# Last row tile in column halves, slots in two alternating chains, expert numbers read between constant products, output base formed ahead

## Chip, core and metric

One core of a Trainium2 chip. The metric is the device time of one execution in microseconds (us). PE is TensorE, DVE is VectorE, ACT is ScalarE, POOL is GpSimd and SP is SyncE, which here only starts DMAs.

## The reference

Input: 1250 nodes with rows of 512 fp32 values, and 20000 edges (src, dst). Two residual layers:

```python
xn = layernorm(x)
x  = x + gnn(xn) + mix(xn)      # gnn: segment sum over edges, relu(. @ W1 + b1) @ W2 + b2; mix: linear attention, 8 heads
xf = layernorm(x)
scores = softmax(xf @ Wg + bg)  # 8 experts
e, sc  = argmax(scores), max(scores)
out = x + sc * (relu(xf @ W1[e] + b1[e]) @ W2[e] + b2[e])
```

Each row goes to one of eight experts with 256 hidden units.

## The kernel before

The rows are padded to 1280, ten tiles (T) of 128. A matrix operand is kept as a sum of two fp16 parts, high and low, so a product is three matmuls (`three`: high by high, high by low, low by high). ACT writes the high part of an operand, DVE the low part by subtraction. The order on every engine is written out by hand, one program per engine, tied by semaphores.

The first 235 us are normalization, edge counts, keys, values, queries, aggregation and the row tiles' sums. What the change touches begins with `rows_2(t)`: PE sums the GNN's second layer and the attention output of row tile t, and DVE adds the sum to the residual rows X (line 1320), takes mean and variance (L1322, L1324). ACT scales the row into the buffer qf (L918), PE transposes it (L603, four transposes of 128x128 into a PSUM bank), ACT copies the transposed tile to fp16 (L908), DVE subtracts for the low part (L1338), and PE computes the gate's logits (`gate`, L610). This is one row tile; earlier tiles are covered by the sums of the next ones. The tenth tile has nothing behind it.

Row statistics and gate logits are then finished in two groups, row tiles 0 to 4 and 5 to 9. For the second group DVE runs `inverse_2(1)` (from L1003; ACT's square root at L913 comes before it) and `route(1)`, which picks the expert of every row, PE counts the rows ahead of each row in its expert (`rank`, L622), and DVE turns counts into places: the number of 128-row tiles per expert (L1416), their running sum (`base`), the place of a row inside its expert plus 128 times its base (`picked`, L1379, L1381), tile and place in the tile (`tiles_of`, `slots`), and two comparison tables, slot_low and slot_tile, whose product with the row number (L1432) PE multiplies out (L657) into the list of rows of each of the ET = 17 expert tiles. POOL gathers those rows from DRAM (`gather`, L356, at most two in flight); SP had stored X there, two row tiles per DMA.

Meanwhile PE, ACT and DVE each load the expert numbers of the 17 tiles from SBUF into registers (`experts_of`, `reg_load`, L688 on PE). PE's loads are separated by constant products without use (`keep_busy`, L385), and PE multiplies out the probability of every place (L695, L696). An expert tile j then goes through

- ACT `rows_f` (L954): scale and shift of the gathered rows; PE `turn_f` (L665): four transposes
- ACT `turned_f` (L942) and DVE `turned_f` (L1460): high and low part
- PE `layer1` (24 matmuls), ACT `relu_f` (L949, two calls), DVE `relu_f` (L1468, L1470)
- PE `layer2` (6 matmuls), DVE `rows_out` (L1477: product plus bias row of the expert) and `rows_sum` (L1482: times the probability, plus the row), POOL's scatter to the output (L369).

PE's order in the loop is turn_f(j+2), layer1(j+1), layer2(j). DVE's is rows_out(j-1), turned_f(j+2), rows_sum(j-1), relu_f(j+1). A `settled()` is a wait for all operations of DVE marked with `step`.

Of the kernel before, what the change touches and what calls it, by code (L numbers as in the profile page):

```python
# [7 lines left out]
ALU = mybir.AluOpType  # L8
# [92 lines left out]
def build(nc, x, edges, edge_dst, edge_cols, wk, wq, wv, g1, g2, w1, w2, wg, rows, b2f, cols, cf, ch, out):  # L101
    ctx = ExitStack()
    with ctx:
# [123 lines left out]
        tile_h = sm(T // 2).bitcast(F16)  # L227
        low_h = sm(T).bitcast(F16).rearrange("p (t j) -> p t j", j=2)
        prob, prob_h, prob_l = sm(T), sm(T // 2).bitcast(F16), sm(T // 2).bitcast(F16)
        prob_s = sm(ET)  # L230
# [36 lines left out]
        scale_ok, scaled_ok = sems("scale_ok scaled_ok")  # L267
        hot_ok, rank_done, low_ok, tile_ok, prob_ok, prob_done, probs_in = sems("hot_ok rank_done low_ok tile_ok prob_ok prob_done probs_in")
# [46 lines left out]
        def _(sp):  # L315
# [60 lines left out]
        def _(pe):  # L376
# [221 lines left out]

            def turn_2(t):
# [50 lines left out]
            turn_2(T - 1)  # L650
# [62 lines left out]
        def _(act):  # L713
# [207 lines left out]
            for t in range(T):  # L921
                if t >= 1:
                    high_2(t - 1)
                scaled(t)
# [8 lines left out]
            root_2(1)  # L933
            high_2(T - 1)
# [47 lines left out]
        def _(dve):  # L982
# [335 lines left out]
            def rows_2(t):  # L1318
                dve.wait_ge(l_done, t + 1)
                dve.scalar_tensor_tensor(X[:, t, 0:D], ps[:, 5 + t % 2, :], HS, X[:, t, 0:D], ALU.mult, ALU.add).then_inc(l_free, 1)  # L1320
                dve.wait_ge(l_free, t + 1)
# [47 lines left out]
            def slots(a, b):  # L1369
                step(dve.scalar_tensor_tensor(low_h[:, a:b, :], slot[:, a:b].unsqueeze(2).to_broadcast([P, b - a, 2]), HALF,  # L1370
                                              tile_h[:, a:b].unsqueeze(2).to_broadcast([P, b - a, 2]), ALU.add, ALU.subtract))
                settled()
# [20 lines left out]
            for t in range(T):  # L1393
# [12 lines left out]
                if t == 7:  # L1406
# [3 lines left out]
                    slots(*GR[0])  # L1410
            low_2(T - 1)
# [5 lines left out]
            settled()  # L1417
            step(dve.scalar_tensor_tensor(tri_p, tiles.unsqueeze(1).to_broadcast([P, NE, NE]), ROUND,
# [129 lines left out]
```

## Time and profile before

| | |
|---|---|
| median of 3 runs | 318.83 us (318.81 to 319.21) |
| the profiled execution | 318.61 us |
| its span, first to last instruction | 316.8 us |
| busy PE / DVE / ACT / POOL | 289.8 / 238.7 / 168.8 / 37.2 us |
| mean granted clock of PE | 0.977 of 2.4 GHz |

The span is what the trace covers; 1.8 us of the profiled execution lie around it. Start times in the profile count from the start of the span. The end of a matmul is modelled. A bracket behind a row tells how long the engine was idle before it and what it waited for.

### The profile page before, as it was taken

The numbers are of one execution on the slowest core, as the hardware profiler recorded it, in microseconds if no ns is written. First come the engines' busy times: TensorE is split into PE (matmuls) and PEld (weight loads), VectorE is DVE, ScalarE is ACT, GpSimd is POOL, SyncE is SP. The second block draws the span as 40 slices with busy tenths as digits, with TensorE's granted clock in tenths as the row PEclk, the third lists the DMA queues.
The fourth block names the chain that finished last, engine by engine and source line by source line (L and its number), as shares of the span: only waits on it lengthen the run. The fifth ranks groups of instructions, "written<-read, shape, count | busy, mean of one in ns | idle before, by whom it ended". The sixth has DMA issues, their size and how long they took to land.

```text
span 316.8 us, 6194 instructions
## 1 busy us (share of the span) xinstructions
PE 289.8 (91%) x2285; PEld 178.4 (56%) x2285; DVE 238.7 (75%) x485; ACT 168.8 (53%) x343; POOL 37.2 (12%) x42
## 2 busy tenths in 40 slices
PE   7799998999899999999999999999881989999990
PEld 2355545666465559455555556666450468777760
DVE  3987496788888859787887885558977348888881
ACT  2346576577544343467667795445232165666520
POOL 2001000000000000000000000000000354666432
PEclk9999999999999999999999999999997699999997
DMA  7911342012200002122322342228612243444400
GB/s 261 327 52 36 103 132 70 34 36 64 68 0 2 1 2 77 57 69 74 124 69 73 126 134 66 68 66 298 248 67 56 72 130 98 130 138 151 155 31 0
DMA packets 17310, 29.84 MB, mean 94 GB/s; under 512 B 3628, under 2 KB 8108, under 8 KB 17153
## 3 DMA queue, kind: packets, MB, share of 16 engines
q1 hardware_dynamic: 13232, 20.92, 20.0%
q0 software_dynamic: 2800, 7.30, 7.5%
q10 hardware_dynamic: 1248, 1.22, 1.3%
q8 instruction: 19, 0.31, 0.4%
q14 instruction: 11, 0.08, 0.1%
HBM read 24.25 MB, written 7.09 MB: 99 GB/s over the span
## 4 chain that ended last, share of the span: by engine, by line
PE 72%; DVE 14%; ACT 6%; issue 3%; DMA 2%; POOL 1%; ACTq 0%; DVEq 0%; POOLq 0%
PE ps L379 16%; PE ps L381 16%; PE ps L380 16%; PE ps L519 13%; DVE zone L1029 3%; PE ps L438 3%; ACT zone L725 2%; PE ps L665 2%; DVE zone L1119 2%; DVE small L1147 2%; PE ps L508 1%; DMA one<-edge_dst 1%; DMA two<-token_rows,small 1%; PE ps L396 1%; PE ps L603 1%
## 5 line engine op out<-in xcount | busy, mean ns | idle before, releaser
L379 PE MATMUL ps<-zone 128*128 128x512 f16 (+2 forms) x168 | 61.8, 368 | 1.9 <-DVE zone L1029 1.1
L381 PE MATMUL ps<-zone 128*128 128x512 f16 (+2 forms) x168 | 61.8, 368 | 0.0
L380 PE MATMUL ps<-zone 128*128 128x512 f16 (+2 forms) x168 | 61.8, 368 | 0.0
L356 POOL DMA_INDIRECT two<-token_rows,small x17 | 17.2, 1014 | 231.8 <-DVE small L1439 222.4
L519 PE MATMUL ps<-one,two 128*128 128x420 f16 (+1 forms) x240 | 44.2, 340 | 0.0
L1029 DVE SCALAR_TENSOR_TENSOR zone<-stage,zone 128x1024 f16<-128x1024 f32 x26 | 31.7, 1220 | 6.1 <-ACT zone L725 6.0
L1119 DVE TENSOR_TENSOR zone<-csh,zone 128x1024 f16<-128x1024 f16 (+1 forms) x60 | 35.8, 647 | 0.0
L519 PEld LDWEIGHTS ps<-one,two 128*128 128x128 f16 x240 | 23.5, 98 | 19.3
L840 ACT ACTIVATE qf<-qf,small 128x64 f32<-128x64 f32 x80 | 20.2, 335 | 18.4 <-DVE small L1194 18.4
L725 ACT ACTIVATE zone<-stage 128x1024 f16<-128x1024 f32 x26 | 27.3, 1050 | 0.1
L381 PEld LDWEIGHTS ps<-zone 128*128 128x128 f16 x168 | 16.4, 98 | 17.9
L379 PEld LDWEIGHTS ps<-zone 128*128 128x128 f16 x168 | 16.4, 98 | 16.9 <-DVE zone L1029 1.6
L379 PE MATMUL ps<-one,zone 128*128 128x128 f16 x136 | 24.3, 220 | 1.5 <-DVE one L1460 1.5
L381 PE MATMUL ps<-one,zone 128*128 128x128 f16 x136 | 24.3, 220 | 0.0
L380 PE MATMUL ps<-one,zone 128*128 128x128 f16 x136 | 24.2, 219 | 0.0
L380 PEld LDWEIGHTS ps<-zone 128*128 128x128 f16 x168 | 16.4, 98 | 13.5
L369 POOL DMA_INDIRECT out<-stage,small x17 | 17.1, 1007 | 21.0 <-DVE stage L1482 13.7
L954 ACT ACTIVATE two<-two 128x512 f32<-128x512 f32 x17 | 13.8, 813 | 10.5 <-DMA two<-token_rows,small 10.5
L949 ACT ACTIVATE one<-ps,bias 128x128 f32<-128x128 f32 x34 | 10.6, 364 | 16.1 <-PE ps L381 16.1
L438 PEld LDWEIGHTS ps<-zone 128*128 128x128 f16 x240 | 13.9, 98 | 8.3 <-issue 3.9
L438 PE MATMUL ps<-zone 128*128 128x110 f16 x240 | 16.2, 212 | 2.6 <-DVE zone L1119 2.5
L1460 DVE TENSOR_TENSOR one<-ps,one 128x512 f16<-128x512 f32 x17 | 11.7, 691 | 6.5 <-ACT one L942 6.5
(191 smaller groups left out, 593.7 us busy)
## 6 DMA issues: line engine op xcount, KB each, us to landing
stage<-w SPq DMA_DIRECT2D x16, 512.0 KB, 3.9
token_rows<-X SPq DMA_DIRECT2D x5, 512.0 KB, 8.9
stage<-g SPq DMA_DIRECT2D x4, 512.0 KB, 4.8
one<-b2f SPq DMA_DIRECT2D x1, 2048.0 KB, 9.7
X<-x SPq DMA_DIRECT2D x1, 1024.0 KB
stage<-wk SPq DMA_DIRECT2D x2, 512.0 KB, 4.4
stage<-wv SPq DMA_DIRECT2D x2, 512.0 KB, 4.6
stage<-wq SPq DMA_DIRECT2D x2, 512.0 KB, 3.7
```

Source lines behind the costliest of these rows:

```text
L356: pool.indirect_dma_start(out=rb[:, j, :], out_offset=None, in_=token_rows, in_offset=bass.IndirectOffsetOnAxis(ap=token_i[:, j:j + 1], ax ...
L369: pool.indirect_dma_start(out=out, out_offset=bass.IndirectOffsetOnAxis(ap=token_i[:, j:j + 1], axis=0), in_=yf[:, j % YR, :], in_offset=N ...
L379: pe.matmul(o, lhs[0], rhs[0], start=start, stop=False)
L380: pe.matmul(o, lhs[0], rhs[1], start=False, stop=False)
L381: return pe.matmul(o, lhs[1], rhs[0], start=False, stop=stop)
L438: mm = pe.matmul(ps[:, AB + b, w * KEYS:(w + 1) * KEYS], ohb[:, c, :], ohk[:, c, :], start=(k == 0), stop=(k == WCH - 1))
L519: mm = pe.matmul(o, zz[:, a, s, m * P:(m + 1) * P], at[:, a, n0:n0 + n], start=(a == 0 and s == 0), stop=(a == T - 1 and s == 1))
L725: act.activation(LOADS[i][1], staged(i), ACT.Copy, scale=WS).then_inc(w_hi, 1)
L840: act.activation(qs[s][:, h * DH:(h + 1) * DH], qs[s][:, h * DH:(h + 1) * DH], ACT.Exp, bias=qmax[:, t % 2, h:h + 1]).then_inc(q_exp, 1)
L954: act.activation(xff[:, j % 2, :], rb[:, j, 0:D], ACT.Identity, bias=rb[:, j, D:D + 1], scale=rb[:, j, D + 1:D + 2]).then_inc(f_x, 1)
L1029: dve.scalar_tensor_tensor(LOADS[i][2], staged(i), WS, LOADS[i][1], ALU.mult, ALU.subtract).then_inc(w_lo, 1)
L1119: d = dve.tensor_tensor(o[:, b * GCH:(b + 1) * GCH, :].rearrange("p k (n j) -> p k n j", j=2), csh[:, H_IOTA:H_IOTA + n].rearrange("p (n j ...
```

## The change

Four edits. 1. The tenth row tile is added, scaled, transposed, copied and subtracted in two halves of 256 columns, each on semaphores of its own; the two halves use two PSUM banks. The square root of the second group stands on ACT between the copies of the two halves. 2. The place of a row in its expert is computed without the base (`lg`, `slot`, `hi_f`, `tile_h`), and the base of its expert beside it (`tri_p`, `base`, `oh`, `lmax`), the operations of the two chains taking turns, with one wait for each pair; the sum of both is `tile_b`. 3. PE's register loads 8 to 11 come ahead of the first tile's transposes and 12 to 16 between those of the first and the second, all with constant products; two constant products follow layer 1 of tile 0. ACT handles tile 0's transposed rows ahead of tile 1's rows. 4. `rows_base` computes bias row times probability plus row ahead of the product, and `rows_out` adds the product times probability/64 to it in one operation; a second row of probabilities, `prob_w`, is formed for it.

```diff
             for t in range(0, T, 2):
-                sp.wait_ge(l_free, t + 2)
+                sp.wait_ge(l_free, min(t + 2, T - 1))
+                if t == T - 2:
+                    sp.wait_ge(l_half, 2)
...
+            def turn_last():
+                for h in range(2):
+                    pe.wait_ge(tr_free, T_F + T - 2 + h)
+                    pe.wait_ge(scaled_half, h + 1)
+                    for k in (2 * h, 2 * h + 1):
+                        mm = pe.transpose(ps[:, TB + 1 - h, k * P:(k + 1) * P], qf[:, 2, k * P:(k + 1) * P], ident)
+                    mm.then_inc(turn_half, 1)
...
             def gate(t):
-                pe.wait_ge(tr_free, T_F + t + 1)
+                pe.wait_ge(tr_free, T_F + min(t + 1, T - 1))
                 for k in range(K4):
+                    if t == T - 1 and k % 2 == 0:
+                        pe.wait_ge(low_half, k // 2 + 1)
...
             gate(T - 2)
-            turn_2(T - 1)
+            turn_last()
             gate(T - 1)
...
             mm.then_inc(prob_done, 1)
+            experts += experts_of(range(8, 12), 1)
             turn_f(0, 0)
-            experts += experts_of(range(8, 12), 1)
+            experts += experts_of(range(12, ET), 1)
             turn_f(1, 1)
             pe.wait_ge(w_lo, W_ALL)
-            experts += experts_of(range(12, ET), 0)
             layer1(0, 0, experts[0])
+            keep_busy(2)
...
-            root_2(1)
-            high_2(T - 1)
+            act.wait_ge(tr_done, T_F + T - 1)
+            for h in range(2):
+                c = slice(h * D // 2, (h + 1) * D // 2)
+                act.wait_ge(l_half, h + 1)
+                act.activation(qf[:, 2, c], X[:, T - 1, c], ACT.Copy, scale=row_scale[:, T - 1:T]).then_inc(scaled_half, 1)
+            act.wait_ge(gate_done, T - 2)
+            for h in range(2):
+                act.wait_ge(turn_half, h + 1)
+                act.activation(xg[(T - 1) % 2][0][:, 2 * h:2 * h + 2, :],
+                               ps[:, TB + 1 - h, h * D // 2:(h + 1) * D // 2].rearrange("p (k n) -> p k n", k=2), ACT.Copy).then_inc(high_half, 1)
+                if h == 0:
+                    root_2(1)
...
             rows_f(0)
+            turned_f(0, 0)
             rows_f(1)
-            turned_f(0, 0)
+            turned_f(1, 1)
             rows_f(2)
-            turned_f(1, 1)
...
+                    for h in range(2):
+                        c = slice(h * D // 2, (h + 1) * D // 2)
+                        dve.scalar_tensor_tensor(X[:, t, c], ps[:, 5 + t % 2, c], HS, X[:, t, c], ALU.mult, ALU.add).then_inc(l_half, 1)
+                    dve.wait_ge(l_half, 2)
...
-            low_2(T - 1)
+            for h in range(2):
+                dve.wait_ge(high_half, h + 1)
+                dve.tensor_tensor(xg[(T - 1) % 2][1][:, 2 * h:2 * h + 2, :],
+                                  ps[:, TB + 1 - h, h * D // 2:(h + 1) * D // 2].rearrange("p (k n) -> p k n", k=2),
+                                  xg[(T - 1) % 2][0][:, 2 * h:2 * h + 2, :], ALU.subtract).then_inc(low_half, 1)
             inverse_2(1)
             route(1)
 
             dve.wait_ge(rank_done, 2)
             step(dve.tensor_scalar(tiles, ps[:, PB + 3, 0:NE], 1 / P, ROUND, ALU.mult, ALU.add))
             settled()
+            step(dve.tensor_tensor(lg, ps[:, AB, 0:T * NE].rearrange("p (t e) -> p t e", t=T), ohh, ALU.mult))
+            settled()
             step(dve.scalar_tensor_tensor(tri_p, tiles.unsqueeze(1).to_broadcast([P, NE, NE]), ROUND,
                                           cst[:, C_TRI:C_TRI + NE * NE].rearrange("p (a b) -> p a b", a=NE), ALU.subtract, ALU.mult))
+            step(dve.tensor_reduce(slot, lg, AX.X, ALU.add))
             settled()
             step(dve.tensor_reduce(base, tri_p, AX.X, ALU.add))
+            step(dve.tensor_scalar(hi_f, slot, 1 / P, ROUND, ALU.mult, ALU.add))
             settled()
-            step(dve.scalar_tensor_tensor(rk, base.unsqueeze(1).to_broadcast([P, T, NE]), float(P),
-                                          ps[:, AB, 0:T * NE].rearrange("p (t e) -> p t e", t=T), ALU.mult, ALU.add))
+            step(dve.scalar_tensor_tensor(oh, base.unsqueeze(1).to_broadcast([P, T, NE]), float(P), ohh, ALU.mult, ALU.mult))
+            step(dve.tensor_scalar(tile_h, hi_f, ROUND, float(P), ALU.subtract, ALU.mult))
             settled()
-            picked(T, rk)
-            tiles_of(T)
+            step(dve.tensor_reduce(lmax, oh, AX.X, ALU.add))
+            a, b = GR[1]
+            step(dve.scalar_tensor_tensor(low_h[:, a:b, :], slot[:, a:b].unsqueeze(2).to_broadcast([P, b - a, 2]), HALF,
+                                          tile_h[:, a:b].unsqueeze(2).to_broadcast([P, b - a, 2]), ALU.add, ALU.subtract))
+            settled()
+            step(dve.tensor_tensor(tile_b, tile_h, lmax, ALU.add))
+            places(a, b)
+            settled()
             step(dve.tensor_tensor(slot_tile, csh[:, H_TILE:H_TILE + ET].unsqueeze(1).to_broadcast([P, T, ET]),
-                                   tile_h.unsqueeze(2).to_broadcast([P, T, ET]), ALU.is_equal))
-            slots(*GR[1])
+                                   tile_b.unsqueeze(2).to_broadcast([P, T, ET]), ALU.is_equal))
...
-            def rows_out(j, e):
+            def rows_base(j, e):
                 y = yf[:, j % YR, :]
                 if j >= YR:
                     dve.wait_ge(out_done[j % YR], 16 * (j // YR))
-                dve.wait_ge(f_y, j + 1)
-                dve.scalar_tensor_tensor(y, ps[:, PB + j % 2, :], 1 / WS, b2b[:, bass.ds(e * D, D)], ALU.mult, ALU.add).then_inc(f_yb, 1)
-
-            def rows_sum(j):
+                dve.scalar_tensor_tensor(y, b2b[:, bass.ds(e * D, D)], prob_s[:, j:j + 1], rb[:, j, 0:D], ALU.mult, ALU.add).then_inc(f_yb, 1)
+
+            def rows_out(j):
                 y = yf[:, j % YR, :]
                 dve.wait_ge(f_yb, j + 1)
-                dve.scalar_tensor_tensor(y, y, prob_s[:, j:j + 1], rb[:, j, 0:D], ALU.mult, ALU.add).then_inc(f_out, 1)
+                dve.wait_ge(f_y, j + 1)
+                dve.scalar_tensor_tensor(y, ps[:, PB + j % 2, :], prob_w[:, j:j + 1], y, ALU.mult, ALU.add).then_inc(f_out, 1)
...
+            dve.tensor_scalar(prob_w, ps[:, PB + 1, 0:ET], 1 / WS, None, ALU.mult).then_inc(probs_in, 1)
...
                 if j >= 1:
-                    rows_out(j - 1, experts[j - 1])
+                    rows_out(j - 1)
                 if j + 2 < ET:
                     turned_f(j + 2, j % 2)
-                if j >= 1:
-                    rows_sum(j - 1)
+                if j < ET:
+                    rows_base(j, experts[j])
```

## Rows read from the trace of the kernel before

**Rows 1.** The page, part 4: the chain that ended last, shares of the span.

```profile
PE 72%; DVE 14%; ACT 6%; issue 3%; DMA 2%; POOL 1%; ACTq 0%; DVEq 0%; POOLq 0%
```

**Rows 2.** Windows: busy us of each engine, then PEclk (granted clock), DMA share, GB/s.

```profile
240.50:241.00 0.50, 0.00 (x0) 0.00 (x0) 0.43 (x4) 0.00 (x0) 0.00 (x0) 0.80 0.00 0
...
251.00:251.50 0.50, 0.50 (x4) 0.25 (x3) 0.00 (x0) 0.50 (x1) 0.00 (x0) 0.96 0.70 271
```

**Rows 3.** DVE's timeline, last row tile: start, duration, engine, line, operation [idle before].

```profile
235.73 0.69 DVE L1320 SCALAR_TENSOR_TENSOR X<-ps,X 128x512 f32<-128x512 f32 x1 [0.20 <-PE ps L381]
...
238.55 0.69 DVE L1338 TENSOR_TENSOR qf<-ps,qf 128x512 f16<-128x512 f32 x1 [0.98 <-ACT qf L908]
239.16 0.18 DVE L1003 RECIPROCAL small<-small 128x5 f32<-128x5 f32 x1
```

**Rows 4.** ACT's timeline of the same stretch.

```profile
236.46 0.72 ACT L918 ACTIVATE qf<-X,small 128x512 f32<-128x512 f32 x1 [1.65 <-DVE X L1320]
237.60 0.21 ACT L913 ACTIVATE small<-small 128x5 f32<-128x5 f32 x1 [0.43 <-DVE small L1328]
237.92 0.60 ACT L908 ACTIVATE qf<-ps 128x512 f16<-128x512 f32 x1
```

**Rows 5.** PE's timeline of the same stretch: the four transposes of the last row tile.

```profile
237.23 0.66 PE L603 MATMUL ps<-cst,qf 128*128 128x128 f32 x4 [1.28 <-ACT qf L918]
```

**Rows 6.** Groups by form: line, operation, shapes, count | busy us, mean ns | idle before.

```profile
L796 ACT ACTIVATE one<-ps 128x256 f16<-128x256 f32 x4 | 1.5, 374 | 0.0
...
L1127 DVE SCALAR_TENSOR_TENSOR one<-ps,one 128x256 f16<-128x256 f32 x4 | 1.7, 418 | 0.0
```

**Rows 7.** DVE's timeline from the tile counts to the product with the row numbers.

```profile
242.79 0.17 DVE L1416 TENSOR_SCALAR small<-ps 128x8 f32<-128x8 f32 x1 [0.53 <-PE ps L622]
...
243.50 0.24 DVE L1423 SCALAR_TENSOR_TENSOR small<-small,ps 128x80 f32<-128x80 f32 x1
...
245.00 0.16 DVE L1370 SCALAR_TENSOR_TENSOR small<-small 128x10 f16<-128x10 f32 x1
245.19 0.49 DVE L1374 TENSOR_TENSOR stage<-csh,small 128x640 f16<-128x640 f16 x1
245.60 0.33 DVE L1432 TENSOR_TENSOR stage<-stage,csh 128x170 f16<-128x170 f16 x1
```

**Rows 8.** Line 688, PE's register loads, in two windows: duration ns min/median/max, starts.

```profile
L688 PEldq TENSOR_LOAD <-small x4: 295/296/307, 251.8 to 252.9; - x4
...
L688 PEldq TENSOR_LOAD <-small x5: 297/302/304, 253.6 to 255.1; - x5
```

**Rows 9.** PE's timeline around the probabilities and the first transposes.

```profile
246.27 5.52 PE L385 MATMUL ps<-ctxt 128*128 128x512 f16 x14
...
252.14 0.63 PE L665 MATMUL ps<-cst,two 128*128 128x128 f32 x4
252.61 1.05 PE L385 MATMUL ps<-ctxt 128*128 128x512 f16 x4
```

**Rows 10.** The chain from the gather to layer 1 of tile 1: start, us, what.

```profile
252.71 0.81 ACT two L954
...
254.84 0.87 issue
255.72 0.23 PE ps L379
...
257.90 0.44 PE ps L665 x4
...
259.97 0.28 PE ps L379
```

**Rows 11.** Timeline of the end of the kernel, DVE and POOL.

```profile
309.10 0.69 DVE L1477 SCALAR_TENSOR_TENSOR stage<-ps,one 128x512 f32<-128x512 f32 x1 [0.43 <-PE ps L381]
...
309.83 0.75 DVE L1482 SCALAR_TENSOR_TENSOR stage<-stage,small,two 128x512 f32<-128x512 f32 x1
311.37 0.97 POOL L369 DMA_INDIRECT out<-stage,small  x1 [0.94 <-DVE stage L1482]
```

More of the change, by code:

```diff
@@ L226, in build @@
         lmax, lsum, lpick, slot, hi_f = sm(T), sm(T), sm(T), sm(T), sm(T)
-        tile_h = sm(T // 2).bitcast(F16)
+        tile_h, tile_b = sm(T // 2).bitcast(F16), sm(T // 2).bitcast(F16)
         low_h = sm(T).bitcast(F16).rearrange("p (t j) -> p t j", j=2)
         prob, prob_h, prob_l = sm(T), sm(T // 2).bitcast(F16), sm(T // 2).bitcast(F16)
-        prob_s = sm(ET)
+        prob_s, prob_w = sm(ET), sm(ET)
         token_h = csh[:, H_TOK:H_TOK + T]
@@ L923, in _ @@
                     high_2(t - 1)
-                scaled(t)
+                if t < T - 1:
+                    scaled(t)
                 if t < K4:
@@ L1319, in rows_2 @@
                 dve.wait_ge(l_done, t + 1)
-                dve.scalar_tensor_tensor(X[:, t, 0:D], ps[:, 5 + t % 2, :], HS, X[:, t, 0:D], ALU.mult, ALU.add).then_inc(l_free, 1)
-                dve.wait_ge(l_free, t + 1)
+                if t < T - 1:
+                    dve.scalar_tensor_tensor(X[:, t, 0:D], ps[:, 5 + t % 2, :], HS, X[:, t, 0:D], ALU.mult, ALU.add).then_inc(l_free, 1)
+                    dve.wait_ge(l_free, t + 1)
+                else:
+                    for h in range(2):
+                        c = slice(h * D // 2, (h + 1) * D // 2)
+                        dve.scalar_tensor_tensor(X[:, t, c], ps[:, 5 + t % 2, c], HS, X[:, t, c], ALU.mult, ALU.add).then_inc(l_half, 1)
+                    dve.wait_ge(l_half, 2)
                 dve.bn_stats(stats[:, t, :], X[:, t, 0:D]).then_inc(l2_stat, 1)
@@ L1367, in route, with places @@
                 dve.tensor_tensor(ohh[:, a:b, :], oh[:, a:b, :], lpick[:, a:b].unsqueeze(2).to_broadcast(bge), ALU.is_equal).then_inc(hot_ok, 1)
[L1369 to L1372, printed above, removed]
+            def places(a, b):
                 pairs = [P, b - a, P // 2, 2]
@@ L1417, in _ @@
             settled()
+            step(dve.tensor_tensor(lg, ps[:, AB, 0:T * NE].rearrange("p (t e) -> p t e", t=T), ohh, ALU.mult))
+            settled()
             step(dve.scalar_tensor_tensor(tri_p, tiles.unsqueeze(1).to_broadcast([P, NE, NE]), ROUND,
                                           cst[:, C_TRI:C_TRI + NE * NE].rearrange("p (a b) -> p a b", a=NE), ALU.subtract, ALU.mult))
+            step(dve.tensor_reduce(slot, lg, AX.X, ALU.add))
             settled()
             step(dve.tensor_reduce(base, tri_p, AX.X, ALU.add))
+            step(dve.tensor_scalar(hi_f, slot, 1 / P, ROUND, ALU.mult, ALU.add))
             settled()
-            step(dve.scalar_tensor_tensor(rk, base.unsqueeze(1).to_broadcast([P, T, NE]), float(P),
-                                          ps[:, AB, 0:T * NE].rearrange("p (t e) -> p t e", t=T), ALU.mult, ALU.add))
+            step(dve.scalar_tensor_tensor(oh, base.unsqueeze(1).to_broadcast([P, T, NE]), float(P), ohh, ALU.mult, ALU.mult))
+            step(dve.tensor_scalar(tile_h, hi_f, ROUND, float(P), ALU.subtract, ALU.mult))
             settled()
-            picked(T, rk)
-            tiles_of(T)
+            step(dve.tensor_reduce(lmax, oh, AX.X, ALU.add))
+            a, b = GR[1]
+            step(dve.scalar_tensor_tensor(low_h[:, a:b, :], slot[:, a:b].unsqueeze(2).to_broadcast([P, b - a, 2]), HALF,
+                                          tile_h[:, a:b].unsqueeze(2).to_broadcast([P, b - a, 2]), ALU.add, ALU.subtract))
+            settled()
+            step(dve.tensor_tensor(tile_b, tile_h, lmax, ALU.add))
+            places(a, b)
+            settled()
             step(dve.tensor_tensor(slot_tile, csh[:, H_TILE:H_TILE + ET].unsqueeze(1).to_broadcast([P, T, ET]),
-                                   tile_h.unsqueeze(2).to_broadcast([P, T, ET]), ALU.is_equal))
-            slots(*GR[1])
+                                   tile_b.unsqueeze(2).to_broadcast([P, T, ET]), ALU.is_equal))
             settled()
@@ L1494, in _ @@
             dve.tensor_copy(prob_s, ps[:, PB + 1, 0:ET]).then_inc(probs_in, 1)
-            dve.wait_ge(probs_in, 1)
+            dve.tensor_scalar(prob_w, ps[:, PB + 1, 0:ET], 1 / WS, None, ALU.mult).then_inc(probs_in, 1)
+            dve.wait_ge(probs_in, 2)
             dve.wait_ge(b2f_in, 16)
```

3 lines of the change are left out of this document (2 added, 1 removed).

## The prediction

> **What bounds the kernel now.** I read the chain that ended last first: PE work makes up 72% of it, DVE 14%, ACT 6% [rows 1]. So I looked for the stretches where the chain leaves PE, since every part of the change sits in one of them. From 235.7 us, when the last row tile's output is complete, to 255.7 us, when the first expert matmul starts, PE has nothing to compute on the chain but short pieces; the chain hops DVE, ACT, PE, ACT, DVE, then runs down DVE's small operations, then the gather of rows, then the first tiles' preparation. The second place is the end: behind PE's last matmul DVE works twice on the last tile, then POOL scatters it. In between, 17 expert tiles run on a full PE. A microsecond cut from either place is a microsecond of the kernel, unless something else is late there. The granted clock is at half from 240.8 to about 251.0 us [rows 2].
>
> **Part 1, the last row tile in column halves.** Before: the add on DVE starts at 235.73 and takes 0.69 [rows 3], ACT scales from 236.46 for 0.72, PE's four transposes start at 237.23 and take 0.66 [rows 5], ACT's copy is from 237.92 for 0.60 [rows 4], DVE's subtraction from 238.55, and the next DVE operation (the inverse's first) starts at 239.16, 0.61 later [rows 3]. The hop between two engines is 0.03 to 0.05 throughout. That is 3.43 us from 235.73 to 239.16.
> After, with the half shapes: 256 columns cost 0.42 on DVE and 0.37 on ACT [rows 6], so 0.22 less than ACT's 0.60 for 512; I take ACT's scaling, 0.72 for 512, as 0.50. An independent DVE operation starts about 0.08 before the profiled end of the one in front (239.16 against 238.55 + 0.69), and I let ACT do the same.
> DVE halves: 235.73 to 236.15 and 236.07 to 236.49, so all that follows on DVE in this tile (statistics, variance) is 0.07 late. ACT scales 236.19 to 236.69 and 236.61 to 237.11. Two transposes take 0.66 less two steps of 0.11, 0.44: 236.74 to 237.18 and 237.16 to 237.60. ACT's first copy 237.22 to 237.59. Then the square root, which waits for the variance: 237.60 before [rows 4], 237.67 now, 0.21 long. The second copy starts at 237.80 to 237.91, so ends at 238.17 to 238.28. DVE's first subtraction lies under the square root; the second starts at 238.20 to 238.31, and the inverse 0.34 later, at 238.54 to 238.65. Gain 0.51 to 0.62; I take 0.57. From there to the tile counts at 242.79 nothing changes. The gate's matmuls of the last two column blocks are done some 0.3 behind the second subtraction, under the inverse, as before. SP's store of the last rows waits 0.07 longer and is not on the chain, since the gathers wait for the row numbers some 10 us later.
> Floor of the gain if neither engine overlaps: four extra starts of 0.08, so 0.25. Ceiling 0.65.
>
> **Part 2, two alternating chains on DVE.** Before, the stretch from the tile counts at 242.79 to the end of the row-number product at 245.60 + 0.33 is 3.14 us with 12 operations [rows 7]. After it is 14. In the rows, a dependent operation starts 0.03 after its predecessor's end (245.00 + 0.16 to 245.19) and an independent one 0.08 before it (245.19 + 0.49 to 245.60). Durations by width: 0.17 for 8 or 10 columns, 0.24 for 80, 0.22 for 64, 0.49 and 0.33 as now. In order, start to start: tile counts 0.20, product 0.27, triangle 0.15, slot sum 0.27, base sum 0.14, rounding 0.20, base product 0.16, tile 0.21, base pick 0.16, low 0.19, tile with base 0.09, places 0.41, slot_tile 0.37, slot_token 0.33. Sum 3.15. The two extra operations cost what the hidden gaps give, and slot_tile to slot_token, which had two operations between them, is now exposed. I take 0; bounds 0.2 gained (gaps smaller behind the second chain) and 0.66 lost (no overlap at all: durations 3.41 and 13 gaps of 0.03 make 3.80).
> The Trainium skill says of this ("VectorE: DVE Perf Modes", Rules for kernel authors) that a flush happens behind every operation regardless, and that one should minimize the number of operations and not the semaphores. By it the 14 operations cost 3.80, not 3.15. The trace disagrees where it shows an independent pair: the start-to-start of 0.41 for a 0.49 operation.
>
> **Part 3, expert numbers and constant products.** PE's queue executes one register load in 0.30 us [rows 8]; spacing is 0.37 to 0.38 (four from 251.8 to 252.9, five from 253.6 to 255.1). Before, the last five came behind the second tile's transposes: they ended near 255.4, DVE's operand was ready at 254.84, and layer 1 began at 255.72, 0.87 later [rows 10]. That gap is what the edit removes. But the four loads, 4 x 0.38 + 0.15 = 1.7, now come ahead of the first tile's transposes, and five, 2.0, between them and the second's.
> New times, all on the old clock (subtract 0.57 afterwards). The 20 probability matmuls leave PE at 252.14, where the transposes began [rows 9]; four constant products of 0.22 (1.05 less the 0.16 that the last runs past its step, by four) lie behind them, so the transposes start at 253.0 if the loads run ahead in the queue, and at 253.4 if they start only at 251.8 as now. ACT no longer holds the copy of tile 0 behind the rows of tile 1: transposes 0.63, copy 0.04 + 0.52, scaling of tile 1's rows 0.81 [rows 10] + 0.04, tile 1's transposes 0.44: 2.48. The five loads take about as long, 2.0 to 2.1 + 0.44, in parallel. Layer 1 starts at 255.5 to 255.9 against 255.72. I take 255.7, a gain of nothing: the 0.87 is spent on the four loads that came ahead. Bounds: 0.3 gained, 0.4 lost.
> The Trainium skill ("Advanced Engine Details and Errata", Engine Queue Depths) gives TensorE a queue of 64. By that the 40 instructions of the 20 products would not stop the loads behind them, which favours 255.5.
> keep_busy(2) behind layer 1 of tile 0 is 0.44 of PE. But layer 1 of tile 0 is slow, 255.72 to 257.90, and tile 1's, from 257.90 + 0.44 to 259.97, is 1.63 [rows 10], which I read as PE waiting for its queue; there the products partly fill a hole. I take 0.1 lost; bounds 0 and 0.44. ACT is not late for tile 2: it scales its rows behind the copy of tile 1, so 0.04 + 0.52 + 0.81 after tile 1's transposes, under the 2 us of tile 0's layer 1. DVE now forms the base of tile 0 ahead of tile 1's hidden units, which come 0.7 later for it; between a tile's layer 1 and layer 2 PE runs another tile's layer 2, transposes and layer 1, over 2 us (six 512-column matmuls at 0.22, 0.44, and a layer 1), and that covers it.
>
> **Part 4, output base ahead.** One DVE operation of 0.75 and its hop leave the end: the last product starts at 309.10, the addition of rows at 309.83 and the scatter at 311.37 [rows 11]. Now the product itself ends the tile: 0.73 + 0.02 to 0.05 saved, and about 0.1 of register work in front of it may go with it. I take 0.79. The base operation is of the same size and takes the place of the old sum in each of the 17 turns of the loop, so DVE's load stays; it lies under PE's last layer. POOL is free: the scatter of the tile before moves ahead by the same. Bounds 0.7 and 0.9. The second row of probabilities (one 0.17 operation) is hidden under the gather.
>
> **The sum.** 0.57 + 0 - 0 - 0.1 + 0.79 = 1.26. The profiled execution, 318.61 with span 316.8, becomes 317.35; the median lies 0.22 above it, so 318.83 - 1.26 = 317.6.
>
> **The rivals.**
> A, as summed: 317.6, own range 317.2 to 318.0. Chance 0.55.
> B, the expert stage eats the front's gain: four loads ahead of the first transposes are not covered, or keep_busy costs in full. 0.57 - 0.4 - 0.3 + 0.79 = 0.66, 318.2. For it: the loads are serial and 0.38 each. Against: PE still has 0.9 of constant products to run behind 252.14. Chance 0.17, half of it within 0.2%.
> C, more is gained: loads run far ahead and layer 1 starts from the data, front 0.62, +0.3 and tail 0.9: 1.8, 317.0. Chance 0.10.
> D, DVE's independent operations don't overlap with waits between: 1.26 - 0.66 = 0.6, 318.2. This is the rule above. Against: rows 7. Chance 0.06, half within 0.2%.
> E, the front's gain and the tail's are both met by something late behind them (the gathers' landing, POOL's closing work): 318.8. The gathers follow the row numbers at once, and nothing else waits. Chance 0.05.
> F, slower: the clock. PE sits at half clock until 251.0 [rows 2] after a steady run from 246.3 [rows 9]. If, with the run moved ahead, the rise comes late, all PE work behind 255.1 takes twice its time, half a microsecond lost for each one. It decides from 257.7 on (2.5 us x 0.5 = 1.26); a rise at 261.3 would cost 3.1 and give 320.7. Against: PE is busier ahead of the rise, not less. Chance 0.07.
>
> **How the numbers follow.** 0.2% is 0.64 us, about what a measurement of this kernel can tell from no change. Faster: 0.55 + 0.10 + 0.08 + 0.03 = 0.76. Within: 0.09 + 0.03 + 0.05 = 0.17. Slower: 0.07. The range 317.0 to 318.5 holds A, B, D and the near half of C and leaves out E and F.
>
> **What the profile after would show.** Right: the inverse on DVE about 2.86 after the first half add, not 3.43; 3.15 between the tile counts and the last product; five loads between the first two transposes, and layer 1 starting within 0.2 of its last operand; one DVE operation between PE's last matmul and the scatter; half clock for about 10 us. Wrong: the square root or an ACT half on the chain, longer than 0.5; loads holding the transposes of tile 0 beyond 252.9; a larger step per expert tile than now.

## The result

The changed kernel took 316.79 us (median of 5, 316.47 to 317.62) against 318.91 us (median of 5, 318.81 to 319.38): ratio 0.9935, 95% interval 0.9918 to 0.9951, 2.1 us faster. Forecast were 317.6 and a range from 317.0; the direction was right, the gain was larger than the range allowed. A second set of the changed kernel (c_after, below) gave 317.31 (6 executions) against 319.50, ratio 0.9925 (0.9908 to 0.9943). That time lies inside the forecast range, but its gain of 2.2 is again well above the 1.26 that was forecast.

The page of the changed kernel: its span, the granted clock in forty slices, and the shares of the chain.

```profile
span 314.4 us, 6223 instructions
...
PEclk9999999999999999999999999999996699999997
...
PE 75%; DVE 13%; ACT 6%; issue 2%; DMA 1%; POOL 0%; ACTq 0%; POOLq 0%; DVEq 0%
```

The chain is PE's for 75% and not 72% [rows 1]. That is about 236 us and not 228, more than anything the change saved, so the chain runs over other rows and its shares don't measure the gain. The span is 2.4 shorter; 0.35 of that is there before anything of the change runs: DVE's add of the last row tile starts at 235.38, not 235.73, and all of DVE from its first reduction on is that much ahead. That part is chance: in the changed kernel's second profile the add starts at 235.70. So times are read from that add here ("after the add"). It answers to [rows 3]; DVE's timeline, then ACT's [rows 4]:

```profile
235.38 0.76 DVE L1351 SCALAR_TENSOR_TENSOR X<-ps,X 128x256 f32<-128x256 f32 x2 [0.20 <-PE ps L384]
...
237.48 0.79 DVE L1445 TENSOR_TENSOR qf<-ps,qf 128x256 f16<-128x256 f32 x2 [0.19 <-ACT qf L956]
238.19 0.18 DVE L1028 RECIPROCAL small<-small 128x5 f32<-128x5 f32 x1
```

```profile
235.90 0.91 ACT L952 ACTIVATE qf<-X,small 128x256 f32<-128x256 f32 x2 [1.44 <-DVE X L1351]
237.06 0.38 ACT L956 ACTIVATE qf<-ps 128x256 f16<-128x256 f32 x1 [0.25 <-PE ps L607]
237.34 0.20 ACT L927 ACTIVATE small<-small 128x5 f32<-128x5 f32 x1
237.44 0.38 ACT L956 ACTIVATE qf<-ps 128x256 f16<-128x256 f32 x1
```

From the add to the inverse (L1028) it is 2.81 us, where it was 3.43. The square root is followed 0.10 later by the second copy: it costs the path nothing. DVE's two chains, the tile counts and the last three operations [rows 7]:

```profile
241.81 0.17 DVE L1452 TENSOR_SCALAR small<-ps 128x8 f32<-128x8 f32 x1 [0.53 <-PE ps L635]
...
243.83 0.48 DVE L1402 TENSOR_TENSOR stage<-csh,small 128x640 f16<-128x640 f16 x1
244.23 0.33 DVE L1474 TENSOR_TENSOR stage<-csh,small 128x170 f16<-128x170 f16 x1
244.59 0.34 DVE L1477 TENSOR_TENSOR stage<-stage,csh 128x170 f16<-128x170 f16 x1
```

14 operations from 241.81 to 244.59 + 0.34 are 3.12 us; 12 took 3.14. PE around the first expert tile [rows 9], and its loads in two windows [rows 8]:

```profile
250.58 1.43 PE L388 MATMUL ps<-ctxt 128*128 128x512 f16 x4
251.85 0.61 PE L678 MATMUL ps<-cst,two 128*128 128x128 f32 x4
252.31 1.83 PE L388 MATMUL ps<-ctxt 128*128 128x512 f16 x5
253.97 0.62 PE L678 MATMUL ps<-cst,two 128*128 128x128 f32 x4
254.43 0.22 PE L382 MATMUL ps<-one,zone 128*128 128x128 f16 x1
```

```profile
L701 PEldq TENSOR_LOAD <-small x4: 295/298/310, 250.1 to 251.3; - x4
...
L701 PEldq TENSOR_LOAD <-small x5: 297/298/302, 251.8 to 253.4; - x5
```

Layer 1 starts 19.05 after the add; it was 255.72 - 235.73 = 19.99 [rows 3, 10]. So it starts 0.94 earlier, 0.62 of it by part 1. The gap of 0.87 has gone, and both groups of loads stand ahead of transposes. The end, DVE and POOL [rows 11]:

```profile
307.49 0.75 DVE L1527 SCALAR_TENSOR_TENSOR stage<-ps,small,stage 128x512 f32<-128x512 f32 x1 [0.39 <-PE ps L384]
309.03 0.97 POOL L372 DMA_INDIRECT out<-stage,small  x1 [0.84 <-DVE stage L1527]
```

From DVE's product to POOL's scatter 1.54 us, where it was 311.37 - 309.10 = 2.27; and the product starts 0.11 nearer to PE's last matmul, as the expert's register work moved to the base operation (by the code, the bias row's address). Together 0.84.

### The profile page after: what moved, and what is told of

Its sections match the earlier page's. It is cut to its first block, busy times and chain, and to the rows that moved or that the text cites. A ratio compares the mean times of both kernels' runs of the same rounds, so it can differ in the third digit from the quotient of the medians.

```text
span 314.4 us, 6223 instructions
## 1 busy us (share of the span) xinstructions
PE 291.6 (93%) x2292; PEld 178.9 (57%) x2292; DVE 239.5 (76%) x490; ACT 168.7 (54%) x345; POOL 41.5 (13%) x42
## 4 chain that ended last, share of the span: by engine, by line
PE 75%; DVE 13%; ACT 6%; issue 2%; DMA 1%; POOL 0%; ACTq 0%; POOLq 0%; DVEq 0%
PE ps L382 16%; PE ps L384 16%; PE ps L383 16%; PE ps L522 13%; DVE zone L1054 3%; PE ps L441 3%; PE ps L388 3%; PE ps L678 2%; ACT zone L739 2%; DVE zone L1144 2%; DVE small L1172 2%; PE ps L511 1%; PE ps L399 1%; DMA one<-edge_dst 1%; PE ps L614 1%
## 5 line engine op out<-in xcount | busy, mean ns | idle before, releaser
L522 PEld LDWEIGHTS ps<-one,two 128*128 128x128 f16 x240 | 23.5, 98 | 19.3
L384 PEld LDWEIGHTS ps<-zone 128*128 128x128 f16 x168 | 16.4, 98 | 17.9
L383 PEld LDWEIGHTS ps<-zone 128*128 128x128 f16 x168 | 16.4, 98 | 13.5
L384 PE MATMUL ps<-one,zone 128*128 128x128 f16 x136 | 24.0, 219 | 0.0
L382 PE MATMUL ps<-one,zone 128*128 128x128 f16 x136 | 24.0, 219 | 0.0
L383 PE MATMUL ps<-one,zone 128*128 128x128 f16 x136 | 23.9, 219 | 0.0
L372 POOL DMA_INDIRECT out<-stage,small x17 | 21.4, 1257 | 15.4 <-DVE stage L1527 12.3
L441 PE MATMUL ps<-zone 128*128 128x110 f16 x240 | 16.2, 212 | 2.6 <-DVE zone L1144 2.4
L388 PE MATMUL ps<-ctxt 128*128 128x512 f16 x50 | 17.2, 484 | 1.4 <-POOL ctxt L347 1.3
```

Source lines behind the costliest of these rows:

```text
L372: pool.indirect_dma_start(out=out, out_offset=bass.IndirectOffsetOnAxis(ap=token_i[:, j:j + 1], axis=0), in_=yf[:, j % YR, :], in_offset=N ...
L382: pe.matmul(o, lhs[0], rhs[0], start=start, stop=False)
L383: pe.matmul(o, lhs[0], rhs[1], start=False, stop=False)
L384: return pe.matmul(o, lhs[1], rhs[0], start=False, stop=stop)
L388: pe.matmul(ps[:, bank, :], ctxt[0][:, 0, :], ctxt[0].rearrange("p k n -> p (k n)"), start=True, stop=True)
L441: mm = pe.matmul(ps[:, AB + b, w * KEYS:(w + 1) * KEYS], ohb[:, c, :], ohk[:, c, :], start=(k == 0), stop=(k == WCH - 1))
```

## The experiments

**Each part undone by itself, from the changed kernel.** Part 1:

```diff
-            turn_last()
+            turn_2(T - 1)
...
+            root_2(1)
+            high_2(T - 1)
...
+            low_2(T - 1)
```

> The changed kernel with the tenth row tile in one piece again; the other three parts stay. Theory M (each part gives what the two traces show): the step from DVE's add of the last row tile to the inverse is 3.43 us again, 0.62 more than the 2.81 of the changed kernel, and the time is 0.6 above it, so 1.5 below the kernel before. Theory N (the surplus over the prediction came from the halves' neighbourhood, for example the gate or the square root): more than 0.9 is lost with this part alone.

Measured: 317.50, ratio to the kernel before 0.9940 (0.9923 to 0.9956), which is 0.2 to 0.7 above the changed kernel's two sets. DVE's timeline:

```profile
235.86 0.69 DVE L1330 SCALAR_TENSOR_TENSOR X<-ps,X 128x512 f32<-128x512 f32 x1 [0.20 <-PE ps L382]
...
239.29 0.18 DVE L1013 RECIPROCAL small<-small 128x5 f32<-128x5 f32 x1
```

3.43 us again. The halves give 0.62 there.

Part 2: `picked`, `tiles_of` on one chain again.

> The changed kernel with base, place and tile in one chain of 12 dependent operations again. Theory M: from the tile counts to the end of the product with the row numbers 3.14 us instead of 3.12, and where places is computed ahead of the last product rather than first, at most 0.1 apart; the time is that of the changed kernel within 0.2. Rival: the two chains are where the surplus lies, and the time is 0.4 or more longer.

Measured: 317.61 (0.9947, 0.9932 to 0.9962). The stretch is 3.15 and not 3.11 to 3.12: 0.04 by the trace. The median is 0.3 to 0.8 longer all the same, the rival's number, for a reason that this stretch doesn't show; w_u2 below repeats the run with the clock kept up.

Part 3:

```diff
-            experts += experts_of(range(8, 12), 1)
             turn_f(0, 0)
-            experts += experts_of(range(12, ET), 1)
+            experts += experts_of(range(8, 12), 1)
             turn_f(1, 1)
             pe.wait_ge(w_lo, W_ALL)
+            experts += experts_of(range(12, ET), 0)
             layer1(0, 0, experts[0])
-            keep_busy(2)
```

> The changed kernel with PE's register loads, ACT's order of tile 0 and 1, and no constant products behind layer 1, as before the change. Theory M (the expert stage gives 0.45, 0.28 until layer 1 and 0.17 behind it): layer 1 starts 0.87 us behind DVE's operand again, and the time is 0.45 above the changed kernel. Theory N (as predicted: the four loads ahead of the first transposes eat it, and the constant products cost 0.1): the time is 0.1 below the changed kernel or the same.

Measured: 317.85 (0.9950, 0.9932 to 0.9968): 0.5 to 1.1 lost, not gained, though the intervals of the two kernels overlap. And its trace had something new: from 255.7 to 259.1 the clock was at half again. Of its six executions the three with a mean granted clock of 0.975 or 0.976 took 317.99 to 318.43, the three with 0.979 took 317.18 to 317.70.

Part 4: `rows_out` and `rows_sum` as before.

> The changed kernel with product plus bias row and then probability plus row, two operations on DVE for each tile, again. Theory M: two operations stand behind PE's last matmul, POOL's last scatter starts 0.83 later relative to it, and the time is 0.8 above the changed kernel, with the same step of 3.07 per expert tile. Rival: the loop gains too (one wait fewer for each tile), and more than 1.1 is lost.

Measured: 318.47 (0.9967, 0.9952 to 0.9983). The end of its timeline:

```profile
308.97 0.69 DVE L1522 SCALAR_TENSOR_TENSOR stage<-ps,one 128x512 f32<-128x512 f32 x1 [0.43 <-PE ps L384]
...
309.69 0.75 DVE L1527 SCALAR_TENSOR_TENSOR stage<-stage,small,two 128x512 f32<-128x512 f32 x1
311.24 0.97 POOL L372 DMA_INDIRECT out<-stage,small  x1 [0.94 <-DVE stage L1527]
```

2.27 from product to scatter again. The median lost 1.2 to 1.7, more than 0.84. That is the rival's number, but not its reason: from tile 3's to tile 16's transposes both kernels take 39.93 us, so the loop didn't change. And layer 1 started at 20.01 after the add, 0.96 later than in the changed kernel, though nothing in front of it differs. What differs is the moment at which the granted clock came back from half to full (its return): 15.4 after the add here, 13.5 there.

**The clock's return.** Both kernels once more:

> The changed kernel once more, a second profile. In the six executions profiled so far the granted clock came back to full between 13.0 and 15.4 us after DVE's add of the last row tile, and that moment is not tied to anything PE did. Theory K (the clock's return sets when the constant products leave PE, and with them the register loads queued behind): layer 1 starts 19.0 after the add where the clock returns at 13.5, and up to 20.0 where it returns at 15.4. Rival: layer 1 starts at 19.05 whatever the clock does.

> The kernel before once more, a second profile, on the same chip as the changed one. Theory K: the order before depends on the clock's return too; layer 1 starts 19.99 after the add with a return at 15.3, and up to 0.7 earlier with one at 13. The time of the changed kernel is 1.5 to 2.1 less. Rival: 19.99 whatever the clock does.

c_after: 317.31 (0.9925, 0.9908 to 0.9943). c_before: 319.04, ratio to its own repetitions 0.9986 (0.9974 to 0.9998), so two sets of one kernel can differ by 0.1%. c_after is 1.7 below c_before and 2.2 below those repetitions. Windows of c_after (busy us by engine, then PEclk):

```profile
248.00:250.00 2.00, 2.00 (x6) 0.76 (x5) 0.00 (x0) 0.00 (x0) 1.00 (x1) 0.50 0.53 136
250.00:252.00 2.00, 2.00 (x27) 1.02 (x24) 0.23 (x2) 0.82 (x1) 1.00 (x1) 0.85 0.43 128
```

and of the changed kernel's first profile:

```profile
248.00:250.00 2.00, 2.00 (x8) 0.79 (x7) 0.00 (x0) 0.12 (x1) 0.86 (x1) 0.77 0.62 167
```

Read from such windows and the timelines of PE, in us after DVE's add, for the kernels with the new order (u1_whole_tile and b_part3, with their whole last tile, less 0.63):

| | clock back | first of loads 8 to 11 | transposes of tile 0 | layer 1 |
|---|---|---|---|---|
| no_kb2 | 12.5 | 14.25 | 15.95 | 18.54 |
| changed kernel | 13.5 | 14.77 | 16.47 | 19.05 |
| u1_whole_tile | 13.5 | 14.75 | 16.45 | 19.13 |
| u2_one_chain | 14.4 | 15.20 | 16.91 | 19.57 |
| c_after | 14.9 | 15.45 | 17.30 | 19.88 |
| b_part3 | 15.1 | 15.53 | 17.39 | 20.01 |
| u4_two_at_end | 15.4 | 15.70 | 17.40 | 20.01 |

The later the clock returns, the longer the 14 constant products ahead of the probabilities run at 0.43 each and not 0.22, the longer PE's queue is full, and the later the loads behind it start; layer 1 follows the transposes by 2.6 to 2.7 in each. The table alone only shows that these times move together; warm_front and short_train below test it. The Trainium skill ("TensorE: Matmul & The Clock Gate", What's actually happening) says that the gate watches activity on a clock of its own that doesn't start with the kernel. The traces fit that: the return moves over 2.9 us while PE does the same thing, and so does the fall ahead of it, 3.3 to 5.7 us after the add.

c_before, with the order before, is another case, and there Theory K failed. Its chain, ACT's scaling of tile 1's rows, and two windows:

```profile
254.89 0.93 issue
255.81 0.23 PE ps L379
```

```profile
252.75 0.81 ACT L954 ACTIVATE two<-two 128x512 f32<-128x512 f32 x1 [1.03 <-DMA two<-token_rows,small]
```

```profile
252.00:256.00 4.00, 2.46 (x15) 1.16 (x13) 0.69 (x1) 2.17 (x4) 1.77 (x3) 1.00 0.44 120
256.00:260.00 4.00, 4.00 (x41) 3.89 (x40) 1.38 (x3) 1.80 (x5) 2.03 (x3) 0.57 0.44 130
```

The return was early (13.6), yet layer 1 started at 20.18: there it follows tile 1's transposes by 2.2 (2.1 in the first profile), five loads, and those follow the landing of tile 1's rows. That holds in all five profiles with the order before: layer 1 starts 3.0 to 3.1 us after ACT begins to scale tile 1's rows (252.71 to 255.72 in [rows 10], 252.75 to 255.81 here; b_fill, w_before and u3_old_order likewise), whether the clock returned at 13.0, at 15.7, or never fell there. And PE, with 2.46 us of work in 4, is granted half the clock from 256.1 to 259.5, in full work. From layer 1 to the transposes of tile 3 that took 6.12 us where the first profile has 5.45 and the changed kernel 5.28. Such a second fall seems to be the rule rather than the exception. Only profiles show it directly, but a mean clock of every execution is on record: of 81 executions of the kernel before in five sets, 62 had a mean granted clock of 0.975 or less and a median of 319.6, 19 had more and a median of 318.8. c_before's profile (0.973) belongs to the first, the profile that the prediction read (0.977) to the second. The mean is a rough mark: it also moves with the length of the other stretches at half clock.

The clock kept up through the front (warm_front):

```diff
+            pe.wait_ge(l_free, T - 1)
+            keep_busy(4, PB + 1)
             turn_last()
+            keep_busy(2, PB + 1)
             gate(T - 1)
+            keep_busy(10, PB + 1)
             rank(1)
+            keep_busy(13, PB + 1)
```

> The changed kernel with 29 further constant products on PE in its gaps behind the last row tile (4, 2, 10 and 13, each group shorter than its gap), so that the clock doesn't fall there. Theory K: the constant products between the first loads then take 0.22 each, the register loads start as soon as the sequencer reaches them, and layer 1 starts at 18.9 to 19.1 after the add in each execution; the time is 0 to 0.5 below the changed kernel of the same call. Rival: the clock has no part in it, and the products only cost; the time is the same or longer.

Measured: 316.05, and the four executions lie between 316.02 and 316.07; ratio 0.9892 (0.9875 to 0.9909). That is 1.3 below c_after, more than the 0 to 0.5 expected. The clock did not fall until PE's work was done. PE's timeline (its add starts at 235.70):

```profile
251.59 0.61 PE L683 MATMUL ps<-cst,two 128*128 128x128 f32 x4
...
254.19 0.22 PE L382 MATMUL ps<-one,zone 128*128 128x128 f16 x1
```

Layer 1 at 18.49, 0.4 earlier than Theory K had it, loads from 14.13: this is the floor of the table. And the other way to it, fewer products in the queue (short_train):

```diff
             mm.then_inc(inv_done, 1)
-            keep_busy(6)
+            keep_busy(2)
```

> The changed kernel with 2 in place of 6 constant products behind the product with the row numbers, so 0.9 to 1.7 us less on PE ahead of the probabilities. Theory K: PE's queue no longer holds the loads, and with any return of the clock layer 1 starts at 18.9 to 19.1 after the add. Rival: less work on PE keeps the clock down longer and layer 1 or the first expert tiles run at half clock; 1 us or more is lost.

Measured: 316.34 (316.10 to 316.57), 0.9903 (0.9888 to 0.9917), layer 1 at 18.51 with a return at 13.3. Its rival, a clock kept down, did not come. The mechanism of Theory K holds both ways, though its 18.9 to 19.1 was too late: whichever of clock or queue is taken out, layer 1 sits at 18.5.

**What part 3 gains.** The gap of the kernel before filled, nothing else (b_fill):

```diff
-            experts += experts_of(range(12, ET), 0)
+            experts += experts_of(range(12, ET), 1)
```

> The kernel before with one constant product behind each of PE's last five register loads; nothing else. Theory F (PE's empty 1.5 us between the second tile's transposes and layer 1 makes the clock fall a second time in many executions, and part 3 gains because it fills that gap): no execution shows a second fall, no mean clock below 0.976, layer 1 starts where it did, and the median is 0.4 to 0.7 below the kernel before. Rival (part 3's surplus is the earlier start of layer 1 alone): the time stays within 0.2.

Measured (b_fill): 319.12 against 319.44, ratio 0.9995 (0.9980 to 1.0010). Its profile has no second fall, and executions with a mean clock of 0.975 or less were 2 in 12 and not 3 in 4, which speaks for the gap as what lets the clock fall. The gain isn't shown: the interval runs from 0.6 faster to 0.3 slower, so it holds both none and most of the 0.4 to 0.7 expected. Its layer 1 started at 20.32, as tile 1's rows landed late (ACT scales them from 17.27 after the add, in the first profile from 16.98), not because of the filler. Three of its executions without a low clock took 319.6 to 320.6, so the second fall is not the only thing that makes an execution long.

Part 3 alone (b_part3):

> The kernel before with part 3 alone: the loads ahead of and between the transposes with their constant products, two behind layer 1, and ACT's new order. Theory F: no second fall, and 0.5 to 1.0 below the kernel before; from layer 1 of tile 0 to the transposes of tile 3 it is 5.27 us and not 5.45. The prediction's step: plus or minus 0.1.

Measured (b_part3): 318.53, 0.9976 (0.9964 to 0.9988), 0.4 to 1.2 us faster than the kernel before; 5.25 from layer 1 to tile 3's transposes and no second fall in the profile, as expected. Three of its twelve executions have a mean clock of 0.975 or less, two of them among its fastest (317.83 and 318.14).

Without the two products (no_kb2):

> The changed kernel without the two constant products behind layer 1 of tile 0. Theory Q (there PE waits for its queue, so the products cost nothing, and they give the queue time to fill): from layer 1 of tile 0 to the transposes of tile 3 5.27 us as with them, or up to 5.45. Rival (they cost PE what they take, 0.1 to 0.44): 4.83 to 5.17, and the time falls by as much.

Measured (no_kb2): 317.19 (0.9940, 0.9922 to 0.9958), the changed kernel's time. Layer 1 of tile 0 takes 1.77 us to tile 2's transposes and those take 3.44 to tile 3's, 5.21 together; with the products it is 2.21 and 3.07, 5.28. So the products cost 0.44 where they stand and give 0.37 back behind, 0.07 in all. The kernel before has 2.01 and 3.44: what part 3 shortens is layer 1 of tile 0, by 0.24. Now that the loads stand ahead of the transposes, its matmuls can gather in PE's queue; that this is the reason is argued, not shown.

**Level ground.** With the clock kept up, executions of the new order vary less, and each part is measured against warm_front's 316.05. (w_before, w_part3, w_u1 and w_u4 ran on another chip than warm_front; the kernel before took 319.22 there and 319.50 here, so differences to warm_front are good to some 0.3.) The front's four `keep_busy` calls are the same (3 in place of 2 where the last tile is whole). First the kernel before (w_before):

> The kernel before with 30 constant products in PE's gaps behind the last row tile, so that the clock stays up there. Theory K: its executions agree within 0.1 unless the clock falls in the gap ahead of layer 1; layer 1 starts 19.3 to 19.5 after the add. If the gap still lets the clock fall in many executions (theory F), the time is 318.3 to 318.6, else 317.8.

Measured (w_before): 319.64 (318.55 to 322.28, 12 executions), 1.0010 (0.9985 to 1.0035), and layer 1 at 20.89, not 19.3 to 19.5: tile 1's rows landed late, and layer 1 is 3.0 behind them as always in this order. Level it is not: in the profiled execution the clock fell at 256.1, and 8 of 12 have a mean clock of 0.990 or less (318.9 to 322.3); the four others gave 318.55 to 319.08. Keeping the clock up in front does not help the old order.

With part 3 (w_part3):

> The same with part 3 alone. With both grounds levelled, part 3 is worth what its order gives: layer 1 at 19.1 after the add (18.49 + 0.63), 5.26 on to the transposes of tile 3 where it was 5.45, so 0.4 below the kernel above, or 1.2 if that one lost to a fall. The prediction's step: 0.1 above it.

Measured (w_part3): 317.81, 0.9945 (0.9924 to 0.9966): 1.8 below w_before, and 0.8 below the middle of its four executions with the high clock. Layer 1 at 19.30, 0.2 late, as tile 1's rows landed only at 17.9 after the add. The 0.8 is part 3's worth without the clock. It is of the size of the 0.87 in [rows 10], but no trace shows that it is the same time.

Parts 1, 4 and 2 undone (w_u1, w_u4, w_u2):

> The changed kernel with the clock kept up and the tenth row tile in one piece. The changed kernel with the clock kept up took 316.05. Part 1 is worth 0.63: 316.68. Rival (the halves' gain lies under PE's loads): 316.1 to 316.3.

> The changed kernel with the clock kept up and two DVE operations for each tile's output, as before. Part 4 is worth 0.84: 316.89. Rival (something behind the last scatter covers part of it): under 316.7.

> The changed kernel with the clock kept up and the single chain. Part 2 is worth 0.04: 316.05 to 316.15. Rival: 0.3 or more.

Measured: w_u1 316.90 (0.9917, 0.9896 to 0.9939), 0.85 more, by the trace 0.63 at layer 1 and at the end; the rest fits its later start, as its add stands at 236.13 of the span and warm_front's at 235.70. w_u4 316.83 (0.9922, 0.9900 to 0.9944), 0.78 more. w_u2 315.91 (0.9883, 0.9867 to 0.9900), 0.14 less: the two chains are worth nothing. So the 0.3 to 0.8 of u2_one_chain were not the chain; its profile fits the clock's return (14.4, with layer 1 at 19.57), its other executions were not profiled.

**Loads out of the way.** PE's last loads in the tile loop, one for each turn: first seven of them, with two left between the transposes (warm_late), then five, with loads 8 to 11 and two constant products each between the transposes (w_late_fill):

```diff
                 if j + 1 < ET:
                     layer1(j + 1, (j + 1) % 2, experts[j + 1])
+                if len(experts) < ET:
+                    experts += experts_of([len(experts)], 0)
                 layer2(j, j % 2, experts[j])
```

> The kernel with the clock kept up through the front, and with seven of PE's register loads (tiles 10 to 16) moved out of the way into the first seven turns of the tile loop, one for each turn ahead of layer 2, without keep_busy(2). Theory K: the loads are what holds layer 1 once the clock is up (18.49 after the add); now tile 1's rows are last, and it starts at 17.5 to 17.7, so the time is 0.8 to 1.0 below the 316.05 of the kernel with the clock kept up. Rival: a load of 0.38 in a turn of 3.07 makes the queue run dry in each of the seven turns, the step grows to 3.2 or more and the gain is gone.

> The changed kernel with the clock kept up; tile 0's transposes directly behind the probabilities, loads 8 to 11 between tile 0's and tile 1's transposes with two constant products each, loads 12 to 16 one for each turn of the loop, no keep_busy(2). Theory K: nothing falls, layer 1 starts at 17.7 to 18.3 after the add in place of 18.49, as tile 1's rows land; the turns with a load cost at most 0.1 each. 315.3 to 316.0. Rival (the loads in the loop cost more than they gave): over 316.2.

Measured: warm_late 317.03 (0.9926, 0.9911 to 0.9942). PE waited 2.2 us for tile 1's rows and the clock was at half from 255.0 to 258.4; layer 1 at 19.17, not 17.5 to 17.7. w_late_fill 316.46 (0.9899, 0.9882 to 0.9915): no fall, layer 1 at 18.14, 0.35 earlier than warm_front, but from there to tile 3's transposes 5.67 and not 5.26, and 0.33 more from there to tile 16's. Both rivals held in the main: five loads in the loop cost 0.74 and save 0.35 ahead of it. The best kernels here are warm_front and w_u2, 3.4 to 3.7 us below the kernel before.

## Why the prediction was wrong

**Part 1, right.** 0.57 forecast, 0.62 to 0.63 in the traces with and without it.

**Part 2, right.** 0 forecast with 3.15 for 14 operations; 3.12 measured. The 3.80 of rival D, worked out for no overlap at all, did not come, as an independent operation starts 0.08 ahead of the profiled end of the one before it. The Trainium skill ("VectorE: DVE Perf Modes", Rules for kernel authors) says to minimize the number of operations and not of semaphores. The traces differ from it here, as both counted: two operations more and fewer waits came out even, 3.12 for 14 and 3.15 for 12 in one chain (u2_one_chain).

**Part 3, wrong.** The step that failed is "I take 255.7, a gain of nothing: the 0.87 is spent on the four loads that came ahead": with the "0.1 lost" behind it, part 3 went into the sum at -0.1. Measured were 0.4 to 1.2 gained on the kernel before alone (b_part3) and 0.8 with the clock kept up (w_part3). The four parts by themselves, 0.63 + 0 + 0.8 + 0.84, make 2.3, where 1.7 to 2.2 was measured for the whole. Three things were missing.
First, the loads were timed from one profile in which the clock returned at 15.3. With such a return the step was even too hopeful: u4_two_at_end has layer 1 at 20.01 and forecast was 19.4, the front's whole 0.63 is gone there, as in rival B. The sign "loads holding the transposes of tile 0 beyond 252.9" came true in c_after (253.0) and u4_two_at_end (253.2). But the return moves by 2.9 us from one execution to another, and each microsecond earlier brings layer 1 some 0.5 forward, down to 18.5.
Second, the gap ahead of layer 1 was priced as 0.87 of waiting. That the clock can fall again behind it, 0.67 us more in c_before's trace, could not be seen in the profile read, which is without it; the clocks of many executions show two groups, 0.8 apart in their medians.
Third, the two products were priced rightly, 0.1 against 0.07, and the reading that they "partly fill a hole" holds (no_kb2). What was left out is that layer 1 of tile 0 itself gets 0.24 shorter: to tile 3's transposes it went from 5.45 to 5.28, 0.17 gained.
As a sum (an estimate, since few executions were profiled): layer 1 of the five profiles with the changed front (table, without u1_whole_tile and b_part3) is on average at 19.4, of the order before at 20.1 (19.99 and 20.18), 0.7 gained where 0.57 was forecast; behind it 0.17 and, for 3 in 4 executions, 0.67 more; the end 0.84. That makes 2.2. So the time 255.7 itself (on the old clock) was right on average, by luck: the clock's return, on which it hangs, was no term of it. What was wrong is "a gain of nothing": the larger part of what part 3 gave lies behind that moment, and the largest term, 0.5 for the second fall, rests on one trace and the mean clocks.

**Part 4, right.** 0.79 forecast, 0.84 in the traces, 0.78 on level ground.

**The rivals.** Rival C's 317.0 was nearest, for its first reason in part (loads far ahead, layer 1 at 18.5 to 19.1). Rival F had the clock's late return as a price paid behind layer 1; it is paid ahead of it, through the queue. And by the mean clocks the change was in most executions spared a fall rather than given one: none of its eleven lies below 0.977.

What stays open: what the second fall costs over many executions. It is 0.67 in one trace, but b_fill, which mostly avoids it, could not be told from no gain. In the order before, layer 1 hangs on the landing of tile 1's rows; why that landing scatters (16.2 to 17.9 after the add) was not followed up.

## What to carry to other kernels

Ahead of trusting a stretch with little PE work in one profile, look at the mean granted clock and the time of every execution: two groups are a reason to profile one of each. Constant products that keep a clock up are work in PE's queue too, and register loads queued behind them pay for it; fewer of them (short_train), or enough in the gaps ahead that the clock stays up (warm_front), both took that away. An operation removed behind the last matmul counts in full, and halving the last tile's relay through the engines is worth what the shapes say.

## What the runs showed of the hardware

A register load on PE takes 0.30, one every 0.38, and it does not wait for the matmuls ahead of it to be computed: in the changed kernel load 8 starts at 250.15, while the 20 probability products ahead of it run from 250.07 to 250.73. The clock came back 12.5 to 15.4 us after the same instruction, in profiles of the same front. It was granted at half in full work too, 256.1 to 259.5 in c_before, behind four microseconds in which PE worked for 2.46. ACT overlaps operations too: the square root of 0.20 started 0.10 ahead of the second copy, the copy not waiting for its end. With the clock kept up in front, warm_front's four executions agreed within 0.05 us, where the same kernel without the front's products spread over 1.4 (c_after); w_u2, w_part3, w_u1 and w_u4 spread over 0.4 to 0.8.
